# Differential attention and sparse FFN on eight cores: Q evicted to a staging tile and laid out by GpSimd

## The chip, the cores and the metric

One Trainium2 chip, all eight of its cores. Each core computes 1024 of the 8192 tokens through the whole layer, with no exchange between cores. The metric is the device time in microseconds of the slowest core.

## The reference

One pre-norm transformer layer on x of 8192 x 2048 (fp32):

```
x = x + attn(layernorm(x))
x = x + ffn(layernorm(x))

attn: q, k = split(x @ Wq.T) * 64**-0.5, split(x @ Wk.T)      # 2 sets of 16 heads of 64
      v    = x @ Wv.T                                          # 16 heads of 128
      att  = softmax(einsum('bnqd,bnkd->bnqk', q, k))          # per token n: 32 heads x 32 heads
      diff = att[:, :, :16, :16] - lam * att[:, :, 16:, 16:]
      out  = einsum('bnah,bhnd->bnad', diff, v), rms-normed per head, * (1 - LAM_INIT)
      return out @ Wo.T + bo
ffn:  h = silu(x @ w_gate) * (x @ w_up);  keep the 2 largest of every 4 of h;  return h @ w_down
```

The attention mixes the heads of one token with each other, never two tokens. So its matrices are small: for each token, queries of 16 + 16 heads against keys of 32 heads, over 64 features.

## The kernel before

**Tiling.** A core's 1024 tokens are two halves of 512. Features lie on the 128 partitions (activations `act[hf]` are 16 chunks of 128 features by 512 tokens), weights come in tiles of 128 x 2048 bf16 through eight slots `ws`, loaded by SyncE in the order of use. Every product is a "dense block": 16 accumulating matmuls of 128 x 512 into one of three PSUM banks `pd` (L411; L401 for V, which has tokens on the partitions). A block may start when the bank used three blocks before has been emptied.

**Order.** One list, `BLOCKS`, orders all blocks, and every engine walks through it: V, Q, K of half 0 (16 blocks each); then half 1 with Q and K in turn (`q`, `k`, `q`, `k`, ...), then its V; the Wo blocks; and the FFN blocks (gate, up, down). Small work is attached to block numbers. Four LayerNorm blocks of 128 tokens are worked inside the Q blocks of half 0 (`LN1_AT`): their x tiles for b = 6 and 7 are loaded from GpSimd's queue (L293).

**Q and K.** Block i of Q gives, for head i, 128 features (two sets of 64) by 512 tokens. ScalarE evicts it (L510). K goes into `kt[hf]` with the layout (token, head): 512 elements, one every 32 bytes. Q goes into `qt[hf]` with the layout (token parity, head, token pair): two runs of 256 adjacent elements, read from PSUM with a step of two.

**Attention.** A unit u is 64 tokens; units 0 to 7 are half 0 and are worked while half 1's Q and K blocks run, units 8 to 15 during the FFN of half 0. The block numbers are in `BASE`: logits(u) follows block 2 + 4u of half 1's Q/K blocks for u < 8, values(u) come 4 and 6 blocks later. GpSimd's queue fetches for each unit, in this order and two blocks ahead of the logits: three transfers of keys from `kt` to `kd[u % 2]` (L301 to L303, the first for 128 partitions, the others swap the two sets of 64), then the V gather from DRAM to `v4[u % 2]` (L308; the profile calls the tile v). The fetch of unit u waits for the logits of u-2, its gather for the values of u-2.

logits(u) is 64 small matmuls with 64 weight loads (L360). Each takes a pair of tokens: 64 rows (one feature set) by 32 columns (2 tokens x 16 heads of Q) as weights, 64 columns of K as moving operand. Four output strips of 32 partitions and two halves of the rows make eight tiles of the array:

```python
q = qt[u // 8][:, :].rearrange("p (x r) -> p r x", x=2 * H)
pair = 32 * (u % 8) + t // 2
ins = e.matmul(lg[32 * tp:32 * tp + 32, 512 * s + 64 * g:512 * s + 64 * (g + 1)],
               q[rows, pair], kv[rows, t:t + 2], start=True, stop=True)
```

The 32 weight columns of a pair are thus 256 elements (512 bytes) apart. After that VectorE subtracts the row maximum, ScalarE takes the exponential, VectorE makes the weights, TensorE the values, and a normalised result goes back into `act`.

**GpSimd** computes nothing but two memsets at the start (L281); it issues V stores (L288), the x loads, the fetches and the gathers, and half of the output stores.

Of the kernel before, what the change touches and what calls it, by code (L numbers as in the profile page):

```python
# [9 lines left out]
BF16 = mybir.dt.bfloat16  # L10
U16 = mybir.dt.uint16
AF = mybir.ActivationFunctionType
# [5 lines left out]
H = 16  # L18
# [25 lines left out]
def dense_blocks():  # L44

    qkv = [[(k, 0, i) for k in "vqk" for i in range(NCH)],
           [(k, 1, i) for i in range(NCH) for k in "qk"] + [("v", 1, i) for i in range(NCH)]]
    o = [[("o", hf, i) for i in range(NCH)] for hf in range(2)]
    f = [ffn_blocks(hf) for hf in range(2)]
    return qkv[0] + qkv[1][:-8] + o[0] + qkv[1][-8:] + f[0][:-10] + o[1] + f[0][-10:] + f[1]  # L50


BLOCKS = dense_blocks()
# [50 lines left out]
def build_program():  # L104
# [20 lines left out]
    def place(name, cols, dt, at=None):  # L125
        size = cols * (4 if dt == F32 else 2)
        off = top[0] if at is None else at
        if at is None:
            top[0] += -(-size // 32) * 32
        return nc.alloc_sbuf_tensor_at(name, [128, cols], dt, offset=off)  # L130
# [3 lines left out]
    qt, kt = [None] * 2, [None] * 2  # L134
# [45 lines left out]
    lex = place("lex", 2, F32)  # L180
    lnl = place("lnl", 1, F32)
    cm = place("cm", 4, F32)

    pd = [stk.enter_context(nc.psum_tensor("pd%d" % k, [128, 512], F32)) for k in range(3)]
    lg = stk.enter_context(nc.psum_tensor("lg", [128, 1024], F32))
# [3 lines left out]
    def sem(name):  # L189
        return stk.enter_context(nc.semaphore(name))  # L190
# [7 lines left out]
    l1_cast, l1_sq, l1_mm, l1_m2 = sem("ln1_cast"), sem("ln1_square"), sem("ln1_sums"), sem("ln1_mean2")  # L198
    l1_var, l1_log, l1_rs, l1_cen, l1_ap = (sem("ln1_var"), sem("ln1_log"), sem("ln1_rstd"), sem("ln1_centred"),
                                            sem("ln1_applied"))  # L200
    v_ev, qk_ev = sem("v_evicted"), sem("qk_evicted")
    v_st = [sem("v_stored%d" % k) for k in range(4)]
    kd_in = [sem("kd_in%d" % k) for k in range(2)]
    v4_in = [sem("v4_in%d" % k) for k in range(2)]
# [12 lines left out]
    def emptied(n):  # L217
        signal = left_bank[BLOCKS[n][0]]
        return signal, sum(1 for m in range(n + 1) if left_bank[BLOCKS[m][0]] is signal)

    def w_slot(w):
        return ws[w % NSLOT]
# [24 lines left out]
    with nc.Block("main") as blk:  # L247
# [30 lines left out]
        @blk.gpsimd  # L278
        def _(e):
            for k in range(2):  # L280
                e.memset(bd[k][:, :], 0.0).then_inc(a_bd, 1)  # L281
            stored = 0
            for n, (kind, hf, i) in enumerate(BLOCKS):
                if kind == "v":
                    q, tb = i // 4, i % 4
                    t0 = HALF * hf + 128 * tb
                    e.wait_ge(v_ev, stored + 1)
                    e.dma_start(vd[t0:t0 + 128, 512 * q:512 * (q + 1)], vtk[stored % 4][:, :]).then_inc(v_st[stored % 4], 16)  # L288
                    stored += 1
                for b in (6, 7):  # L290
                    if n == LN1_AT[b] - 4:
                        e.wait_ge(l1_ap, b - 1)
                        e.dma_start(xs_of(b), x_d[b]).then_inc(x_in[b], 16)  # L293
                for u in range(16):
                    if n == BASE[u] - 2:
                        ah = u // 8
                        sl = slice(1024 * (u % 8), 1024 * (u % 8 + 1))
                        e.wait_ge(qk_ev, 32 * (ah + 1))
                        if u >= 2:
                            e.wait_ge(a_lg, u - 1)  # L300
                        e.dma_start(kd[u % 2][:, 0:1024], kt[ah][:, sl]).then_inc(kd_in[u % 2], 16)  # L301
                        e.dma_start(kd[u % 2][0:64, 1024:2048], kt[ah][64:128, sl]).then_inc(kd_in[u % 2], 16)
                        e.dma_start(kd[u % 2][64:128, 1024:2048], kt[ah][0:64, sl]).then_inc(kd_in[u % 2], 16)  # L303
                        for k in range(4):
                            e.wait_ge(v_st[k], 64 * (ah + 1))
                        if u >= 2:
                            e.wait_ge(a_pv, 2 * (u - 1))
                        e.dma_start(v4[u % 2][:, :].rearrange("p (g d) -> p g d", g=8),  # L308
                                    vd.rearrange("(u g t) (h d) -> u (t h) g d", u=16, g=8, t=8, h=H)[u]
                                    ).then_inc(v4_in[u % 2], 16)  # L310
                if n == BASE[15] + 2:
                    e.wait_ge(a_lg, 16)
                    e.wait_ge(kd_in[1], 48 * 8)
                    for b in range(4):
                        e.dma_start(x1[1][:, 2048 * b:2048 * (b + 1)], x_d[4 + b]).then_inc(xr_in, 16)
                if kind == "d" and hf == 0 and i >= 48:
                    co = i - 48
                    e.wait_ge(yad, 48 + co + 1)
                    e.dma_start(y_d[0, co].rearrange("p (b t) -> p b t", b=4), x1_chunk(0, co)).then_inc(y_out[0], 16)
# [3 lines left out]
        def _(e):  # L323
# [22 lines left out]
                ins.then_inc(l2_mm, 1)  # L346

            def logits(u):
                q = qt[u // 8][:, :].rearrange("p (x r) -> p r x", x=2 * H)
                kv = kd[u % 2][:, :].rearrange("p (j t h) -> p t j h", j=2, t=64, h=H)  # L350
                e.wait_ge(kd_in[u % 2], 48 * (u // 2 + 1))
                if u >= 1:
                    e.wait_ge(a_exp, u)
                for g in range(8):
                    for s in range(2):
                        rows = slice(64 * s, 64 * s + 64)
                        for tp in range(4):
                            t = 8 * g + 2 * tp
                            pair = 32 * (u % 8) + t // 2
                            ins = e.matmul(lg[32 * tp:32 * tp + 32, 512 * s + 64 * g:512 * s + 64 * (g + 1)],  # L360
                                           q[rows, pair], kv[rows, t:t + 2], start=True, stop=True)
                ins.then_inc(a_lg, 1)

            def values(u, k):
# [70 lines left out]
        def _(e):  # L435
# [53 lines left out]
            for n, (kind, hf, i) in enumerate(BLOCKS):  # L489
                if n == 0:  # L490
                    ln1_square(3)
                    ln1_rstd(2)
                if n == 1:
                    ln1_rstd(3)
                if kind == "v":
                    e.wait_ge(blk_mm, n + 1)
                    if evicted_v >= 4:
                        e.wait_ge(v_st[evicted_v % 4], 16 * (evicted_v // 4))
                    e.activation(vtk[evicted_v % 4][:, :], pd[n % 3][:, :], AF.Copy  # L499
                                 ).then_inc(v_ev, 1)  # L500
                    evicted_v += 1
                if kind in "qk":
                    if kind == "q":
                        dst = qt[hf][:, :].rearrange("p (s h r) -> p h s r", s=2, h=H)[:, i]
                        src = pd[n % 3][:, :].rearrange("p (r s) -> p s r", s=2)
                    else:
                        dst = kt[hf][:, :].rearrange("p (t h) -> p h t", h=H)[:, i]
                        src = pd[n % 3][:, :]
                    e.wait_ge(blk_mm, n + 1)
                    e.activation(dst, src, AF.Copy).then_inc(qk_ev, 1)  # L510
                if kind == "o":
                    e.wait_ge(l2_x1, 16 * hf + i + 1)
                    if i >= 2:
                        e.wait_ge(l2_add, 34 * hf + 2 * (i - 1))
                    if i < 2 and hf == 1:
                        e.wait_ge(l2_mm, 1)
                    e.activation(sq2[i % 2][:, :].rearrange("p (b t) -> p b t", b=4), x1_chunk(hf, i), AF.Square  # L517
                                 ).then_inc(l2_sq, 1)
                if kind == "g":
                    gi = 64 * hf + i  # L520
                    e.wait_ge(blk_mm, n + 1)
                    if gi >= 2:
                        e.wait_ge(hid, gi - 1)
                    e.activation(gs[gi % 2][:, :], pd[n % 3][:, :], AF.Silu  # L524
                                 ).then_inc(silu, 1)
                if after_wo(n, 2) is not None:
                    ln2_rstd(after_wo(n, 2))
                for b in (4, 5, 6, 7):
                    if n == LN1_AT[b]:
                        ln1_square(b)  # L530
                    if n == LN1_AT[b] + 2:
                        ln1_rstd(b)
                for u, k in parts_at(n, "meansq"):
                    att_rstd(u, k)
                for u, k in parts_at(n, "values"):
                    att_square(u, k)
                for u, _ in parts_at(n, "exp"):
                    att_exp(u)
# [291 lines left out]
```

## Time and profile before

| | us |
|---|---|
| median of 3 runs | 1846.75 (1846.57 to 1846.91) |
| profiled execution, device time | 1846.9 |
| its span on the slowest core (0) | 1845.3 (cores: 1843.5 to 1845.3) |
| granted TensorE clock, as a share of 2.4 GHz | 0.999 to 1.000 |
| busy: TensorE matmul / VectorE / ScalarE / GpSimd | 1810.3 / 711.7 / 363.0 / 75.3 |

PE is TensorE's matmuls, PEld its weight loads, DVE VectorE, ACT ScalarE, POOL GpSimd, SP SyncE. Durations of single matmuls and loads include their way through the array and overlap each other; how fast they follow one another is read from the busy union or from start to start. L360 is line 360 of the kernel before. The ends of matmuls are modelled. The chain of work that ended last is followed back from the last instruction, at each step to what released it.

### The profile page before, as it was taken

What the parts mean: (1) busy time and instruction counts of PE and PEld (TensorE: products, weight loads), DVE (VectorE), ACT (ScalarE), POOL (GpSimd) and SP (SyncE); (2) the same over time, 40 slices, a digit from 0 to 9 for tenths busy, and PEclk for the clock granted to TensorE, in tenths of its full rate; (3) what the DMA queues carried; (4) which work ended last, traced back from release to release, by engine and by line L of the source; (5) the groups of instructions that cost most, each with busy time, mean ns of one, the idle gap of its engine ahead of it and who ended that gap; (6) DMA issues with size and microseconds to landing.
All of it is one profiled execution on the core that took longest, in us unless ns stands there. A gap on an engine that the chain in (4) does not pass through costs nothing.

```text
span 1845.3 us, 25272 instructions; the slowest of 8 cores (1843.5 to 1845.3 us)
## 1 busy us (share of the span) xinstructions
PE 1810.3 (98%) x9461; PEld 844.3 (46%) x9640; DVE 711.7 (39%) x1068; ACT 363.0 (20%) x447; POOL 75.3 (4%) x124
## 2 busy tenths in 40 slices
PE   5999999999999999999999999999999999999999
PEld 3454444444444444444444444444444444444444
DVE  4030155354545453454243335443343143323411
ACT  3135566312322321221200001000000000000000
POOL 0100111002000000000000000100000000000000
PEclk9999999999999999999999999999999999999999
DMA  7564666456545445444744454644444444444445
GB/s 248 191 216 145 195 180 178 147 171 188 176 163 163 164 154 166 161 152 148 232 158 148 150 192 160 194 156 153 149 157 151 149 157 151 149 156 152 150 156 150
DMA packets 91221, 308.05 MB, mean 167 GB/s; under 512 B 10464, under 2 KB 18912, under 8 KB 89568
## 3 DMA queue, kind: packets, MB, share of 16 engines
q1 hardware_dynamic: 83328, 279.16, 46.8%
q0 software_dynamic: 7776, 27.27, 4.8%
q8 instruction: 80, 1.31, 0.3%
q14 instruction: 37, 0.30, 0.1%
HBM read 285.42 MB, written 12.58 MB: 161 GB/s over the span
## 4 chain that ended last, share of the span: by engine, by line
PE 96%; DVE 1%; DMA 1%; issue 1%; ACT 0%; SPq 0%; DVEq 0%; ACTq 0%
PE pd L411 88%; PE pd L401 6%; DMA ws<-wv 1%; PE lg L360 1%; PE po L371 0%; PE pm L379 0%; PE lg L333 0%; PE lg L336 0%; PE po L333 0%; PE pm L336 0%; ACT L474 0%; DVE xbb L557 0%; SPq L256 0%; SPq L264 0%; DVE mhl L668 0%
## 5 line engine op out<-in xcount | busy, mean ns | idle before, releaser
L411 PE MATMUL pd<-act,ws 128*128 128x512 bf16 x5507 | 1215.3, 379 | 8.1 <-issue 2.1
L411 PEld LDWEIGHTS pd<-act,ws 128*128 128x128 bf16 x5632 | 549.0, 98 | 656.6
L411 PE MATMUL pd<-hid,ws 128*128 128x512 bf16 x2006 | 442.7, 379 | 3.4 <-DVE x1A L737 0.7
L411 PEld LDWEIGHTS pd<-hid,ws 128*128 128x128 bf16 x2048 | 199.7, 98 | 242.6 <-issue 3.8
L727 DVE TENSOR_TENSOR hid<-gs,pd 128x512 bf16<-128x512 f32 x128 | 90.7, 708 | 481.1 <-PE pd L411 458.6
L524 ACT ACTIVATE gs<-pd 128x512 f32<-128x512 f32 x128 | 76.5, 598 | 768.9 <-PE pd L411 749.7
L401 PE MATMUL pd<-ws,act 128*128 128x512 bf16 x501 | 112.7, 381 | 6.3 <-DMA ws<-wv 4.5
L737 DVE TENSOR_TENSOR x1B<-x1B,pd 128x512 f32<-128x512 f32 x64 | 43.6, 687 | 152.2 <-PE pd L411 143.8
L737 DVE TENSOR_TENSOR x1A<-x1A,pd 128x512 f32<-128x512 f32 x64 | 44.2, 700 | 108.0 <-PE pd L411 105.1
L401 PEld LDWEIGHTS pd<-ws,act 128*128 128x128 bf16 x512 | 49.8, 98 | 65.4 <-issue 7.0
L645 DVE TENSOR_TENSOR act<-po,rso 128x512 bf16<-128x512 f32 x32 | 34.1, 1065 | 86.8 <-ACT rso L478 86.6
L610 DVE TENSOR_REDUCE amx<-lg 128x32 f32<-128x1024 f32 x16 | 19.8, 1240 | 71.2 <-PE lg L360 71.2
L524 ACT ACT_TABLE_LOAD x20 | 25.7, 1283 | 79.5 <-PE pd L411 76.6
L510 ACT ACTIVATE kB<-pd 128x512 bf16<-128x512 f32 x16 | 37.4, 2339 | 19.4 <-PE pd L411 19.4
L510 ACT ACTIVATE kA<-pd 128x512 bf16<-128x512 f32 x16 | 37.4, 2335 | 19.6 <-PE pd L411 19.6
L517 ACT ACTIVATE sq<-x1B 128x512 f32<-128x512 f32 x16 | 10.1, 632 | 125.7 <-DVE x1B L713 125.7
L499 ACT ACTIVATE vtk<-pd 128x512 bf16<-128x512 f32 x32 | 19.1, 596 | 74.9 <-PE pd L401 74.9
L556 DVE TENSOR_TENSOR vra<-lg,m2a 128x128 f32<-128x128 f32 x4 | 1.2, 292 | 78.1 <-ACT m2a L446 78.1
L470 ACT ACTIVATE sqo<-po 128x512 bf16<-128x512 f32 x32 | 20.2, 633 | 53.0 <-PE po L371 53.0
L464 ACT ACTIVATE ex<-lg 128x1024 bf16<-128x1024 f32 x16 | 16.4, 1025 | 69.9 <-DVE lg L614 69.8
L639 DVE STREAM_TRANSPOSE bd<-dm 32x256 bf16<-32x256 bf16 x64 | 27.9, 436 | 5.7 <-DVE dm L632 3.4
L474 ACT ACTIVATE pm<-pm,cst_s 128x512 f32<-128x512 f32 x32 | 25.3, 789 | 11.9 <-PE pm L379 11.8
(101 smaller groups left out, 767.7 us busy)
## 6 DMA issues: line engine op xcount, KB each, us to landing
ws<-wg SPq DMA_DIRECT2D x128, 512.0 KB, 3.4
ws<-wu SPq DMA_DIRECT2D x128, 512.0 KB, 3.4
ws<-wd SPq DMA_DIRECT2D x128, 512.0 KB, 3.4
ws<-wv SPq DMA_DIRECT2D x32, 512.0 KB, 4.2
ws<-wq SPq DMA_DIRECT2D x32, 512.0 KB, 4.5
ws<-wk SPq DMA_DIRECT2D x32, 512.0 KB, 3.4
ws<-wo SPq DMA_DIRECT2D x32, 512.0 KB, 3.8
x1A<-x SPq DMA_DIRECT2D x4, 1024.0 KB, 13.4
```

The lines of the kernel that those rows point to most:

```text
L401: ins = e.matmul(bank[:, :], act[hf][:, tok:tok + 128], w_slot(w)[:, 512 * (c % 4):512 * (c % 4 + 1)], start=(c == 0), stop=(c == NCH - 1))
L411: ins = e.matmul(bank[:, :], w_slot(w)[:, 128 * c:128 * (c + 1)], rhs, start=(c == 0), stop=(c == NCH - 1))
L470: e.activation(sqo[:, :], po[k][:, :], AF.Square).then_inc(a_sq, 1)
L474: e.activation(pm[:, :], pm[:, :], AF.Ln, bias=eps_col).then_inc(a_log, 1)
L499: e.activation(vtk[evicted_v % 4][:, :], pd[n % 3][:, :], AF.Copy).then_inc(v_ev, 1)
L510: e.activation(dst, src, AF.Copy).then_inc(qk_ev, 1)
L524: e.activation(gs[gi % 2][:, :], pd[n % 3][:, :], AF.Silu).then_inc(silu, 1)
L610: e.tensor_reduce(amx[:, :], l3, AX.X, ALU.max).then_inc(a_mx, 1)
L639: e.transpose(bd[u % 2][rows, :].rearrange("p (g c) -> p g c", g=8)[:, :, 32 * tp:32 * tp + 32], dm[rows, :].rearrange("p (g c) -> p g c", ...
L645: e.tensor_tensor(act[u // 8][:, :].rearrange("p (h t) -> p h t", h=H)[:, :, t0:t0 + 32], po[k][:, :].rearrange("p (t h) -> p h t", h=H), ...
L727: e.tensor_tensor(hid_chunk(q, s), gs[gi % 2][:, :], bank[:, :], ALU.mult).then_inc(hid, 1)
L737: e.tensor_tensor(x1_chunk(hf, co), x1_chunk(hf, co), bank[:, :].rearrange("p (b t) -> p b t", b=4), ALU.add).then_inc(yad, 1)
```

## The change

ScalarE writes each Q block unchanged into one of two new staging tiles `qst` of 512 bf16. GpSimd copies it from there into `qt[hf]`, now with the layout (token, head) that K has, so the 32 weight columns of a token pair are adjacent. The values are the same, and so are the rows of the logits. A new semaphore `q_lay` counts the copies. ScalarE waits with block k for the copy of block k-2, and logits(u) for all 16 copies of its half. The copy stands in GpSimd's queue at its block's place in `BLOCKS`, ahead of whatever else that block number has there (the x loads, the fetches).

```diff
+    qst = [place("qst%d" % k, 512, BF16) for k in range(2)]
+    def qk_count(n):
+        return sum(1 for m in range(n + 1) if BLOCKS[m][0] in "qk")
...
 (GpSimd, in its walk through the blocks, behind the V store)
+                if kind == "q":
+                    e.wait_ge(qk_ev, qk_count(n))
+                    e.tensor_copy(qt[hf][:, :].rearrange("p (t h) -> p h t", h=H)[:, i], qst[i % 2][:, :]
+                                  ).then_inc(q_lay, 1)
...
 (TensorE, logits)
-                q = qt[u // 8][:, :].rearrange("p (x r) -> p r x", x=2 * H)
+                q = qt[u // 8]
                 e.wait_ge(kd_in[u % 2], 48 * (u // 2 + 1))
+                e.wait_ge(q_lay, 16 * (u // 8 + 1))
...
-                            pair = 32 * (u % 8) + t // 2
+                            col = (64 * (u % 8) + t) * H
-                                           q[rows, pair], kv[rows, t:t + 2], start=True, stop=True)
+                                           q[rows, col:col + 32], kv[rows, t:t + 2], start=True, stop=True)
...
 (ScalarE, eviction)
+                    k = 16 * hf + i
                     if kind == "q":
-                        dst = qt[hf][:, :].rearrange("p (s h r) -> p h s r", s=2, h=H)[:, i]
-                        src = pd[n % 3][:, :].rearrange("p (r s) -> p s r", s=2)
+                        dst = qst[k % 2][:, :]
+                        if k >= 2:
+                            e.wait_ge(q_lay, k - 1)
...
-                    e.activation(dst, src, AF.Copy).then_inc(qk_ev, 1)
+                    e.activation(dst, pd[n % 3][:, :], AF.Copy).then_inc(qk_ev, 1)
```

## Rows read from the trace of the kernel before

**Rows 1.** Page: busy time by engine; the chain by engine and by line.
```profile
PE 1810.3 (98%) x9461; PEld 844.3 (46%) x9640; DVE 711.7 (39%) x1068; ACT 363.0 (20%) x447; POOL 75.3 (4%) x124
...
PE 96%; DVE 1%; DMA 1%; issue 1%; ACT 0%; SPq 0%; DVEq 0%; ACTq 0%
PE pd L411 88%; PE pd L401 6%; DMA ws<-wv 1%; PE lg L360 1%; PE po L371 0%; PE pm L379 0%; PE lg L333 0%; PE lg L336 0%; PE po L333 0%; PE pm L336 0%; ACT L474 0%; DVE xbb L557 0%; SPq L256 0%; SPq L264 0%; DVE mhl L668 0%
```

**Rows 2.** Groups by line and shape: busy us, mean ns | idle before, its releasers.
```profile
L411 PE MATMUL pd<-act,ws 128*128 128x512 bf16 x5507 | 1215.3, 379 | 8.1 <-issue 2.1 <-ACT qB L510 0.2
L411 PEld LDWEIGHTS pd<-act,ws 128*128 128x128 bf16 x5632 | 549.0, 98 | 656.6
...
L371 PE MATMUL po<-bd,v 128*128 128x128 bf16 x128 | 12.4, 219 | 0.0
...
L360 PE MATMUL lg<-kd,qA 64*32 64x64 bf16 x512 | 9.0, 273 | 0.0
...
L360 PEld LDWEIGHTS lg<-kd,qA 64*32 64x32 bf16 x512 | 8.1, 225 | 1.1 <-issue 0.4
...
L281 POOL MEMSET bd<- 128x1024 bf16 x2 | 1.8, 952 | 0.4 <-POOLq L105 0.4
```

**Rows 3.** Timeline, TensorE around the logits of units 0 and 2: start us, us.
```profile
213.29 0.97 PEld L360 LDWEIGHTS lg<-kd,qA 64*32 64x32 bf16 x64 [0.42 <-issue]
213.29 1.08 PE L360 MATMUL lg<-kd,qA 64*32 64x64 bf16 x64
...
214.53 13.76 PE L411 MATMUL pd<-act,ws 128*128 128x512 bf16 x62 [0.16 <-ACT qB L510]
...
244.29 1.15 PE L360 MATMUL lg<-kd,qA 64*32 64x64 bf16 x64
245.60 3.40 PE L411 MATMUL pd<-act,ws 128*128 128x512 bf16 x15 [0.16 <-issue]
```

**Rows 4.** Timeline, ScalarE: the last K eviction of half 0, then two Q evictions.
```profile
203.10 2.33 ACT L510 ACTIVATE kA<-pd 128x512 bf16<-128x512 f32 x1 [1.12 <-PE pd L411]
206.55 0.60 ACT L510 ACTIVATE qB<-pd 128x512 bf16<-128x512 f32 x1 [1.12 <-PE pd L411]
...
237.07 0.59 ACT L510 ACTIVATE qB<-pd 128x512 bf16<-128x512 f32 x1
```

**Rows 5.** Timeline, GpSimd's queue in both halves.
```profile
106.80 0.65 POOL L293 DMA_DIRECT2D xsb<-x  x1 [19.69 <-DVE act L561]
...
206.01 0.54 POOL L301 DMA_DIRECT2D kd<-kA  x1 [86.74 <-ACT kA L510]
...
207.08 0.53 POOL L303 DMA_DIRECT2D kd<-kA  x1
...
237.58 0.94 POOL L308 DMA_DIRECT2D v<-vd  x1 [21.00 <-PE po L371]
```

**Rows 6.** Landing of L303: unit 0; units 3 to 7; six of half 1. Then x loads.
```profile
DMA to landing us min/median/max: 5.4/5.4/5.4
...
DMA to landing us min/median/max: 5.1/5.5/6.2
...
DMA to landing us min/median/max: 2.7/3.5/4.5
...
xsb<-x POOLq DMA_DIRECT2D x2, 1024.0 KB, 6.9
```

**Rows 7.** Timeline, ScalarE in the Q blocks of half 0.
```profile
88.83 0.60 ACT L510 ACTIVATE qA<-pd 128x512 bf16<-128x512 f32 x1 [2.80 <-PE pd L411]
92.28 0.60 ACT L510 ACTIVATE qA<-pd 128x512 bf16<-128x512 f32 x1 [2.85 <-PE pd L411]
...
107.88 0.60 ACT L510 ACTIVATE qA<-pd 128x512 bf16<-128x512 f32 x1 [1.05 <-PE pd L411]
113.19 0.60 ACT L510 ACTIVATE qA<-pd 128x512 bf16<-128x512 f32 x1 [4.71 <-PE pd L411]
...
124.05 1.90 ACT L440 ACTIVATE sqb<-xsb 128x2048 bf16<-128x2048 f32 x1
```

More of the change, by code:

```diff
@@ L200, in build_program @@
                                             sem("ln1_applied"))
-    v_ev, qk_ev = sem("v_evicted"), sem("qk_evicted")
+    v_ev, qk_ev, q_lay = sem("v_evicted"), sem("qk_evicted"), sem("q_laid")
     v_st = [sem("v_stored%d" % k) for k in range(4)]
@@ L502, in _ @@
                 if kind in "qk":
+                    k = 16 * hf + i
                     if kind == "q":
-                        dst = qt[hf][:, :].rearrange("p (s h r) -> p h s r", s=2, h=H)[:, i]
-                        src = pd[n % 3][:, :].rearrange("p (r s) -> p s r", s=2)
+                        dst = qst[k % 2][:, :]
+                        if k >= 2:
+                            e.wait_ge(q_lay, k - 1)
                     else:
                         dst = kt[hf][:, :].rearrange("p (t h) -> p h t", h=H)[:, i]
-                        src = pd[n % 3][:, :]
                     e.wait_ge(blk_mm, n + 1)
-                    e.activation(dst, src, AF.Copy).then_inc(qk_ev, 1)
+                    e.activation(dst, pd[n % 3][:, :], AF.Copy).then_inc(qk_ev, 1)
                 if kind == "o":
```

## Prediction

> **What bounds the kernel now.** I read the page first, for shares and for the chain that ended last. The reader is to see that TensorE is busy 98% of the span and makes up 96% of the chain, while GpSimd is busy 4% [rows 1]. So the only things that move the time are instructions on TensorE that get shorter, and waits that TensorE does not have today. The page also says which part of TensorE the change touches: the logits (L360) are 1% of the chain [rows 1]. The groups by line and shape come next: 64 small matmuls and 64 weight loads per unit, sixteen units; the eight of the first half of the tokens make 9.0 us of matmul, the other eight as much [rows 2]. Then the timelines. TensorE's runs a unit's logits right behind a dense block with no wait, and the next block starts 1.24 to 1.31 us after the logits start (213.29 to 214.53, 244.29 to 245.60) [rows 3]: sixteen units cost about 20.4 us, and only a share of that is to be had. ScalarE's timeline gives the time at which each Q block leaves PSUM [rows 4], GpSimd's the order of its queue [rows 5], and the landing times say how long the transfers behind it take [rows 6].
>
> **What is removed.** The weights of a logits matmul are 32 columns 512 bytes apart, after the change 32 adjacent ones. Its moving operand, its shape and its count stay. What is the load worth? A load of 128 adjacent columns shows 98 ns; a load of these 32 shows 225 ns on average [rows 2], so something costs more per column here, the stride or the queue of eight tiles (two row halves by four output strips). For the bounds I need a price per column: a matmul of 512 columns shows 379 ns and one of 128 shows 219 ns [rows 2], so 160 ns for 384 columns, 0.417 ns each. If the 64 loads of a unit pass one after another at that rate, they take 64 x 32 x 0.417 = 0.85 us; the unit shows 0.97 us of loads [rows 3], and adjacent columns give at most 0.12 us. If instead each tile does its load and its matmul in turn beside the seven others, a unit is 8 rounds of load plus matmul, (32 + 64) x 0.417 = 40 ns each without a penalty, 0.32 us against 1.08 us: at most 0.76 us. The bounds of the gain are 0 and 16 x 0.76 = 12 us. I take 0.06 us a unit, 1 us in all, because the one-after-another sum already accounts for nearly all of the 0.97 us.
>
> The Trainium skill, "TensorE: Matmul & The Clock Gate", section "LDWEIGHTS (loading the stationary operand)", says that a load costs its number of columns whatever else, which would make the gain nothing. The Trainium skill, "SBUF — State Buffer", section "Door 1: The DMA port swizzle", says that an access which moves to a new 16-byte line each time pays a penalty, which would make it real; no row here separates the two.
>
> ScalarE writes Q in one run of 512 instead of runs of 256, and reads PSUM straight instead of with a step of two. An eviction as it is takes 0.60 us [rows 4]. Even if it became shorter, a dense block of 3.45 us hides it whole, and without that cover it would be worth at most 0.6 us a block; I price it at nothing.
>
> **What is added.** 32 copies of 128x512 bf16 on GpSimd, which read straight and write one element in every 32 bytes. No GpSimd row shows such a copy. Its rate from below: the memset of 1024 elements shows 952 ns, so 512 elements 0.48 us [rows 2]. The nearest row in what it writes is ScalarE's K eviction, the same 512 elements into the same pattern: 2.33 us, where the Q eviction with long runs takes 0.60 us [rows 4]. The source differs (PSUM there), the writes do not, and 1.74 us of the 2.33 comes with the writes. I take 2.3 us; a GpSimd that is twice as slow as ScalarE at it, 4.7 us, is the upper bound.
>
> The Trainium skill, "GPSIMD Engine Reference", section "Elementwise — side-by-side cycle accounting", has a one-input loop of 512 elements at about 0.77 us; by that the sum below would come out with no wait at all (0.5 + 0.8 + 5.1 is just the 6.4 us that there are). Against it stands the page "SBUF — State Buffer" of the Trainium skill, same section, with its 16-byte lines, and with its rule the ScalarE rows agree: 2.33 us against 0.60 us.
>
> **Half 0, where the copies come thick.** Q blocks leave every 3.45 us (88.83, 92.28) [rows 7]. ScalarE may write a staging tile when the copy two blocks back is done, so TensorE's bank is late only if a copy takes over 3.45 us. At 2.3 us nothing is late. Behind the copies of blocks 5 and 8 stand the loads of x blocks 6 and 7 (L293). The first goes out at 106.80 now and would at 107.88 + 0.60 + 0.5 + 2.3 = 111.3, landing 6.9 us later at 118.2; the square that needs it starts at 124.05 [rows 5 to 7]. The second moves as far, and its square comes 12 us behind the first. Nothing is lost, the cover is near 6 us; without it each microsecond of lateness would be one on TensorE, whose sums of that block follow the square.
>
> **Half 1, where the order of GpSimd's queue bites.** Now GpSimd has no work between the K fetches of a unit and the next, so it runs ahead: right behind the gather for unit 2, at 237.58, it sends the fetches of kd for unit 3, while the logits of unit 2 themselves run only at 244.29 and those of unit 3 one unit (15.9 us) later [rows 3, 5]. After the change the program order binds: kd(u), L301 to L303, stands behind the copy of Q block 2u of half 1, and this block leaves PSUM only two dense blocks ahead of logits(u). The time that remains, from the end of that eviction to the start of the logits: 207.15 to 213.29 for unit 0 (6.14 us) and 237.67 to 244.29 for unit 2 (6.62 us) [rows 3, 4]; the other six repeat the pattern between these two. Mean 6.4 us.
>
> What has to fit into it:
> - GpSimd's pick-up behind ScalarE: the last kA eviction ends at 205.43 (203.10 + 2.33) and the fetch starts at 206.01: 0.58 us [rows 4, 5]. I take 0.5 us.
> - the copy, 2.3 us (0.48 to 4.7).
> - from the start of the first fetch to the landing of the third. The third starts 1.07 us behind the first (206.01, 207.08) and lands 2.7 to 4.5 us after that, median 3.5 us, when nothing of GpSimd's is in flight (units 10 to 15), and 5.1 to 6.2 us, median 5.5 us, where the V gather (L308) goes ahead of it; in unit 0, with the gather and another unit's fetches right behind, it took 5.4 us [rows 5, 6]. After the change the gather follows (its wait, the values of unit u-2, is over by then). So between 3.8 and 6.5 us; I take 5.1 us, nearer the quiet median (4.6 us), because what follows takes less from the fetch than what goes ahead.
>
> 0.5 + 2.3 + 5.1 = 7.9 us against 6.4: TensorE waits 1.5 us in each of 8 units, 12 us. Bounds of one unit: nothing (0.5 + 0.48 + 3.8 fits) and 0.6 + 2.6 (a copy 0.3 us slower than ScalarE's eviction) + 6.5 - 6.14 = 3.6 us, 28 us in all. Units 8 to 15 pay nothing: their fetches stand behind no copy, and all of Q is laid out long before unit 8. The gather itself, now issued at about 242 instead of 237.58 for unit 2, has over 15 us: the values that read it come four dense blocks behind the logits of 244.29 [rows 3, 5]. VectorE's and ScalarE's attention steps keep their distance to the logits, as all are paced by TensorE's blocks.
>
> **Sum.** +12 - 1 = +11 us against the profiled execution's own time, 1846.9 us (span 1845.3 us and 1.6 us around it), which is 0.15 us above the median of the runs shown: 1858 us.
>
> **The rivals.**
> - *A (my forecast): kd late.* For: the queue order and the 6.4 us are facts of the program and the trace. Against: two of the three terms are bounded, not seen. Own range 1851 to 1872. Chance 0.62.
> - *B: no wait and no gain.* Copy and landing together stay under 5.9 us, and the loads were not held up by their stride, or a small wait and a small gain cancel. 1844 to 1850. Chance 0.14.
> - *C: faster.* The mechanism is the weight load at L360: if the stride is what makes it slow, half of the way to the 0.76 us bound or more, 0.45 us a unit, comes back in 16 units, 7 us; 1840 us. It decides where the wait per unit of half 1 stays under 0.4 us, that is, a copy of under 1.2 us at a landing of 5.1. For: 225 ns for 32 columns beside 98 ns for 128. Against: eight are in the queue at once. Chance 0.15.
> - *D: the copy itself is the bound.* At 4.7 us ScalarE waits for its staging tile: sixteen Q blocks of half 0 come every 4.8 us instead of every 3.45 us, 22 us more, of which the four LayerNorm sums between them (1.86 us each: 107.88 to 113.19 is 5.31 us [rows 7]) give back 7, +15 us, and half 1 waits 0.5 + 4.7 + 5.1 - 6.4 = 3.9 us in 8 units, +31 us: 1893 us. It begins above 3.45 us. Chance 0.09.
>
> **Numbers.** Time 1858 us, that of A. The range 1842 to 1876 us takes in A's bounds (28 us on top gives 1875) and B, and most of C; it leaves out D and the far end of C, under 2 in 10. About 0.2% (3.7 us) is what a measurement of this kernel tells from no change. Faster: C, 0.15. Same: B, 0.14. Slower: A and D, 0.71.
>
> **What would show it.** In the trace after: idle time of TensorE ahead of L360 in units 0 to 7, ended by the kd transfers, about 1.5 us each and none in units 8 to 15; kd of unit u issued directly behind a GpSimd copy of 2.3 us; logits units still 1.1 to 1.3 us long; no wait of ScalarE on the copies; x blocks 6 and 7 loaded 4 to 5 us later with no wait behind. I am wrong if the copy takes a third of what I took, if fetches land in under 4 us behind it, or if the logits shrink to 0.7 us.

## The result, and the profile after

| | before | changed kernel |
|---|---|---|
| median, us | 1846.66 | 1872.18 |
| profiled execution, us (span of its slowest core) | 1846.9 (1845.3) | 1872.2 (1870.7) |
| spans of the eight cores, us | 1843.5 to 1845.3 | 1859.7 to 1870.7 |
| granted clock of the cores | 0.999 to 1.000 | 0.995 to 0.998 |

The ratio is 1.0131 (95% interval 1.0117 to 1.0144): slower, in the forecast direction and inside the range, but by 25 us where I had forecast 11. Medians and ratios, here and below, leave out the executions in which the cores of one die run at a much lower clock than the others (one of four of the changed kernel, 2103.9 us).

The page of the changed kernel, for [rows 1]: busy time; the chain by engine and by line; the new copies (core 2, the slowest).

```profile
PE 1811.9 (97%) x9461; PEld 839.4 (45%) x9640; DVE 713.1 (38%) x1068; ACT 359.9 (19%) x447; POOL 150.0 (8%) x156
...
PE 91%; DMA 3%; issue 2%; DVE 2%; ACT 1%; POOL 0%; SPq 0%; DVEq 0%; POOLq 0%; ACTq 0%
PE pd L420 84%; PE pd L410 6%; DMA kd<-kA 2%; DMA ws<-wv 1%; PE lg L369 1%; DVE xbb L557 0%; DVE xbb L567 0%; ACT qst L520 0%; PE pm L388 0%; PE po L380 0%; POOL kd L310 0%; POOL kd L309 0%; PE pm L344 0%; PE po L341 0%; PE lg L344 0%
...
L296 POOL COPY qB<-qst 128x512 bf16<-128x512 bf16 x16 | 37.5, 2347 | 141.1 <-ACT qst L520 141.1
L296 POOL COPY qA<-qst 128x512 bf16<-128x512 bf16 x16 | 41.9, 2618 | 27.8 <-ACT qst L520 27.8
```

TensorE's share of the chain fell from 96% to 91%; the fetches kd<-kA are now 2% of it. A copy takes 2.35 us in half 1, the price taken from ScalarE's K eviction, and 2.62 us on average in half 0, where some copies meet VectorE (e5 below).

TensorE's timeline of the changed kernel (start us, length us), for [rows 3]; L369 is L360 of before:

```profile
108.39 1.08 PE L341 MATMUL po<-xbb,ones_s 128*128 128x128 bf16 x16 [2.09 <-DVE xbb L557]
...
220.40 0.68 PE L369 MATMUL lg<-kd,qA 64*32 64x64 bf16 x64 [2.81 <-DMA kd<-kA]
221.29 15.45 PE L420 MATMUL pd<-act,ws 128*128 128x512 bf16 x62 [0.22 <-issue]
...
258.28 0.68 PE L369 MATMUL lg<-kd,qA 64*32 64x64 bf16 x64 [2.25 <-DMA kd<-kA]
259.17 5.08 PE L420 MATMUL pd<-act,ws 128*128 128x512 bf16 x15 [0.21 <-issue]
...
278.24 0.68 PE L369 MATMUL lg<-kd,qA 64*32 64x64 bf16 x64 [2.75 <-DMA kd<-kA]
279.13 3.40 PE L420 MATMUL pd<-act,ws 128*128 128x512 bf16 x15 [0.21 <-issue]
```

Four things are to be seen. The logits of units 0 to 7 wait for kd, 1.6 to 2.8 us each. The logits themselves shrank from 1.08 to 0.68 us, and the next block starts 0.89 us behind their start instead of 1.24 to 1.31. The same 15 matmuls behind them take 5.08 us after unit 2 and 3.40 us after unit 3: the clock fell. And a sum of LayerNorm waits 2.09 us for VectorE; a second one, at 143.12, waits 1.71 us.

GpSimd's queue around unit 2, for [rows 5], and the third fetch of all eight units of half 0 (on core 3), for [rows 6]:

```profile
249.29 2.38 POOL L296 COPY qB<-qst 128x512 bf16<-128x512 bf16 x1 [9.39 <-ACT qst L520]
251.25 0.56 POOL L309 DMA_DIRECT2D kd<-kA  x1
...
252.32 0.53 POOL L311 DMA_DIRECT2D kd<-kA  x1
252.84 0.94 POOL L316 DMA_DIRECT2D v<-vd  x1
```

```profile
L311 POOL DMA_DIRECT2D kd<-kA x8: 526/526/526, 214.1 to 340.2; - x8
...
DMA to landing us min/median/max: 4.9/5.3/5.7
```

And the clock, in three stretches behind the logits of units 0 and 1 (the column before the last two is the granted clock as a share of 2.4 GHz):

```profile
222.00:225.00 3.00, 3.00 (x9) 1.07 (x8) 1.86 (x3) 0.83 (x1) 0.00 (x0) 0.50 0.02 5
225.00:231.00 6.00, 6.00 (x29) 2.65 (x28) 4.49 (x9) 3.15 (x3) 0.35 (x1) 0.97 0.26 94
...
241.00:244.00 3.00, 3.00 (x13) 1.14 (x11) 1.80 (x3) 0.90 (x1) 0.00 (x0) 0.76 0.02 5
```

Behind a wait of 2.8 us the engine runs at 1.2 GHz for some 3 us: 9 matmuls start in the 3 us from 222 on. Over the whole execution the dense blocks are busy 8.4 us longer than the 1215.3 us of [rows 2]:

```profile
L420 PE MATMUL pd<-act,ws 128*128 128x512 bf16 x5507 | 1223.7, 381 | 9.2 <-issue 3.4
```

**Where the 25 us are, on core 2.** Waits for kd +18.7 us in eight units. LayerNorm sums +3.8 us. The logits, 16 x 0.39 = 6.2 us less. These make +16.3 us; the slowest span rose by 25.4 (core 2's own by 27.0, from 1843.7). Of the remaining 9 us, 8.4 are the clock, by the busy time of the dense blocks above; the mean clock of 0.995 says much the same, (1 - 0.995) x 1871 = 9.4 us. Core 6, the fastest, has 16.0 us of waits for kd and a clock of 0.998 and ends at 1859.7. The waits vary little from core to core (15.3 to 18.7 us), what the clock costs varies more (1.5 to 8.4 us by the busy time of the dense blocks), and the slowest core sets the time.

### The profile page after: what moved, and what is told of

Its sections match the earlier page's. It is cut to its first block, busy times and chain, and to the rows that moved or that the text cites. A ratio compares the mean times of both kernels' runs of the same rounds, so it can differ in the third digit from the quotient of the medians.

```text
span 1870.7 us, 25382 instructions; the slowest of 8 cores (1859.7 to 1870.7 us)
## 1 busy us (share of the span) xinstructions
PE 1811.9 (97%) x9461; PEld 839.4 (45%) x9640; DVE 713.1 (38%) x1068; ACT 359.9 (19%) x447; POOL 150.0 (8%) x156
## 3 DMA queue, kind: packets, MB, share of 16 engines
q8 instruction: 80, 1.31, 0.3%
## 4 chain that ended last, share of the span: by engine, by line
PE 91%; DMA 3%; issue 2%; DVE 2%; ACT 1%; POOL 0%; SPq 0%; DVEq 0%; POOLq 0%; ACTq 0%
PE pd L420 84%; PE pd L410 6%; DMA kd<-kA 2%; DMA ws<-wv 1%; PE lg L369 1%; DVE xbb L557 0%; DVE xbb L567 0%; ACT qst L520 0%; PE pm L388 0%; PE po L380 0%; POOL kd L310 0%; POOL kd L309 0%; PE pm L344 0%; PE po L341 0%; PE lg L344 0%
## 5 line engine op out<-in xcount | busy, mean ns | idle before, releaser
L296 POOL COPY qB<-qst 128x512 bf16<-128x512 bf16 x16 | 37.5, 2347 | 141.1 <-ACT qst L520 141.1
L296 POOL COPY qA<-qst 128x512 bf16<-128x512 bf16 x16 | 41.9, 2618 | 27.8 <-ACT qst L520 27.8
L327 POOL DMA_DIRECT2D y<-x1A x16 | 11.4, 719 | 293.7 <-DVE x1A L747 289.7
L473 ACT ACTIVATE ex<-lg 128x1024 bf16<-128x1024 f32 x16 | 16.4, 1024 | 88.3 <-DVE lg L624 88.2
L292 POOL DMA_DIRECT2D vd<-vtk x32 | 17.5, 546 | 185.3 <-ACT vtk L508 185.3
```

Source lines behind the costliest of these rows:

```text
L296: e.tensor_copy(qt[hf][:, :].rearrange("p (t h) -> p h t", h=H)[:, i], qst[i % 2][:, :]).then_inc(q_lay, 1)
```

## The experiments

Each kernel's edit is against the changed kernel unless it is said otherwise. Waits and blocks are TensorE's.

| | edit | time, us | ratio to before (95%) | waits for kd, us a core | waits of LayerNorm sums, us |
|---|---|---|---|---|---|
| changed kernel | | 1872.2 | 1.0131 (1.0117, 1.0144) | 15.3 to 18.7 | 3.8 |
| e1 | fetches before the copy | 1845.6 | 0.9993 (0.9983, 1.0003) | 0 | 3.9 |
| e2 | half 0 laid out by ScalarE | 1871.2 | 1.0140 (1.0119, 1.0162) | 15.8 to 18.7 | 4.9 |
| e3 | gather two blocks later | 1864.4 | 1.0095 (1.0079, 1.0111) | 13.3 to 16.1 | 3.8 |
| e4 | all laid out by ScalarE | 1847.0 | 1.0001 (0.9991, 1.0011) | 0.7 at most | 4.8 |
| e5 | e1, copy after the cast | 1840.4 | 0.9966 (0.9950, 0.9982) | 0.1 at most | 0 |
| e6 | e1, sums a block later | 1842.5 | 0.9975 (0.9964, 0.9987) | 0.1 at most | 1.7 |
| e7 | waits filled with matmuls | 1865.7 | 1.0131 (1.0058, 1.0205) | 1.2 to 5.9 + 15.5 filled | 3.8 |
| e8 | before, columns 8 bytes apart | 1841.6 | 0.9969 (0.9956, 0.9982) | 0 | 0 |
| e9 | a quarter of half 1's Q/K weights | 1858.1 | 1.0060 (1.0040, 1.0080) | 7.1 to 9.3 | 3.8 |
| e10, e11, e12 | before, columns 16, 32, 128 bytes apart | 1842.3, 1842.4, 1843.7 (one execution each) | | 0 to 0.3 | 0 |

**e1, the fetches before the copy.**

```diff
-                if kind == "q": <wait, copy>          # behind the V store
...
+                if kind == "q": <wait, copy>          # last in the block's place of the queue
```

> The copy stands last in its block's place of GpSimd's queue, behind the fetches and the x loads; nothing else differs from the changed kernel. Theory 1 (the kd transfers are late because they stand behind the copy): the 18.7 us of waits ahead of L369 go, and with them the clock losses of the dense blocks behind them; left are the two LayerNorm waits (3.8 us) and the shorter logits (-6 us): 1844 to 1848 us. Rival (32 copies on GpSimd hold up VectorE and the fetches wherever they stand): over 1855 us.

```profile
219.86 0.55 POOL L305 DMA_DIRECT2D kd<-kA  x1
...
232.51 2.35 POOL L326 COPY qB<-qst 128x512 bf16<-128x512 bf16 x1 [4.49 <-ACT qst L520]
```

That is its GpSimd queue: the fetch for unit 1 leaves 12 us ahead of that unit's logits (231.84). All waits for kd are gone, all eight clocks are back at 0.999 to 1.000, and the time is 1845.6 us, where theory 1 had it. The same 32 copies run as before, 2.36 us each. So some 27 us of the changed kernel hang on one question of order: what stands ahead of the copy in GpSimd's queue. (The x loads moved ahead of it too, but no wait stood behind them in the changed kernel.) What it does not show is a version clearly better than before: 3.9 us of LayerNorm waits eat most of the 6 us that the logits gain.

**e2, half 0 by ScalarE; e4, both halves.**

```diff
-                        dst = qst[k % 2][:, :]
+                        dst = qt[hf][:, :].rearrange("p (t h) -> p h t", h=H)[:, i]   # e2: hf == 0 only
...                             # GpSimd's copy and the waits of the logits follow
```

> ScalarE writes half 0 of Q straight into the new layout, GpSimd copies half 1 only, in the place of the change. Theory 1 with theory 2 (the copies of half 0 block VectorE's casts and these make the two LayerNorm sums wait): the two waits of 2.09 and 1.71 us go and the kd waits stay: 1865 to 1869 us. Rival to theory 2 (the LayerNorm waits come from the later x loads or from the order of the blocks): the waits stay, 1869 to 1872 us.

> No GpSimd copy at all: ScalarE evicts Q straight into the new layout in one instruction, as K (2.34 us instead of 0.60). If ScalarE still keeps up: only the shorter logits are left (0.39 us in each of 16 units), 1840 to 1842 us. Rival (in half 1 ScalarE has four evictions of 2.34 us and 5.5 us of attention work in the 15.9 us of a unit and comes late with banks or exponentials): over 1850 us.

Neither came as its theory had it: e4's time lies between its two bands, and e2's 1871.2 us lies in the band of the rival, though not for the rival's reason. Without a copy in half 0 VectorE's casts took 1.22 us again, but the waits of the sums did not vanish, they changed owner. The four sums in e2 (core 0):

```profile
96.65 1.05 PE L341 MATMUL lg<-xbb,ones_s 128*128 128x128 bf16 x16 [0.94 <-ACT sqb L452]
...
110.67 1.05 PE L341 MATMUL po<-xbb,ones_s 128*128 128x128 bf16 x16 [1.71 <-ACT sqb L452]
...
130.83 1.05 PE L341 MATMUL lg<-xbb,ones_s 128*128 128x128 bf16 x16 [0.95 <-ACT sqb L452]
...
144.41 1.05 PE L341 MATMUL po<-xbb,ones_s 128*128 128x128 bf16 x16 [1.28 <-ACT sqb L452]
```

A Q eviction of 2.35 us stands ahead of the square that the sum needs, 4.9 us in all on every core. So e2 can't tell what VectorE's long casts cost in the changed kernel; it shows how little room half 0 has: a sum comes one dense block (3.45 us) behind its square and its cast. In half 1 ScalarE did keep up (e4: no wait there but one of 0.7 us on one core), against the rival; the 4.8 us of waits in half 0 take most of the 6 us that the logits gain, and the last 1 us or so is not accounted for.

**e3, the gather two blocks later.**

```diff
+                    if n == BASE[u]:
+                        ah = u // 8
                         for k in range(4): <waits, V gather>
```

> The changed kernel with the V gather of a unit issued two blocks behind its three fetches instead of right behind them. If the gather is what stretches the fetches: first start to third landing falls from 6.1-6.7 us to about 4.6 us (what units 10 to 15 show), the wait per unit from 2.3 us to 0.5 us, 1854 to 1860 us. Rival (the weight loads and the 64-partition transfers set it): landings and time unchanged, 1868 to 1872 us.

On core 3 the third fetch lands 4.8 us after its start instead of 5.3, over all cores the last of the three 6.1 us after the first one's start instead of 6.3. The wait per unit falls by 0.1 to 0.3 us, not by 1.8. The gather is not what stretches the fetches. Yet the time fell by 8 us, to 1864.4, which is in neither band. The mean over the eight cores fell by only 4 us: 1.8 us of waits, and about 2 us of clock by the mean clocks (a loss of 4 us where the changed kernel has 6). The rest is that no core lost as much clock as the worst one of the changed kernel.

**e9, lighter weight loads** (in half 1's Q and K blocks; V's tiles, loaded from unit 6 on, are whole).

```diff
+                if kind in "qk" and BLOCKS[TILES[w][2]][1] == 1:
+                    e.dma_start(w_slot(w)[:, 0:512], w_dram[kind][i][:, 0:512]).then_inc(w_in[w % NSLOT], 16)
+                else: <the whole tile, as before>
```

> The changed kernel, loading only a quarter of each Q and K weight tile of half 1 (the rest of the slot keeps older weights, so that part of the computation is other than the reference's). If the weight loads in the same window are what stretches the three fetches: first start to last landing 4.5 to 5 us instead of 6.3 us, the wait per unit from 2.1 to under 0.8 us, 1855 to 1861 us. Rival (the transfers' own length, two of them over half of the partitions): landings 6 us or more, time within 3 us of the changed kernel.

Five of the logits of units 0 to 7 on core 3, and the third fetch there: six of units 0 to 5, then one behind:

```profile
216.67 0.68 PE L372 MATMUL lg<-kd,qA 64*32 64x64 bf16 x64 [0.79 <-DMA kd<-kA]
232.26 0.68 PE L372 MATMUL lg<-kd,qA 64*32 64x64 bf16 x64 [0.71 <-DMA kd<-kA]
...
295.56 0.68 PE L372 MATMUL lg<-kd,qA 64*32 64x64 bf16 x64
313.36 0.68 PE L372 MATMUL lg<-kd,qA 64*32 64x64 bf16 x64 [2.27 <-DMA kd<-kA]
331.11 0.68 PE L372 MATMUL lg<-kd,qA 64*32 64x64 bf16 x64 [2.19 <-DMA kd<-kA]
```

```profile
DMA to landing us min/median/max: 3.0/3.4/3.8
...
DMA to landing us min/median/max: 5.4/5.4/5.4
```

With a quarter of the weights in the window, first start to last landing is 4.1 to 5.3 us on every core in units 0 to 4, and with whole tiles again, in units 6 and 7, 5.9 to 7.1 us, in one and the same run. So the weight loads beside them stretched the fetches, as expected. They are not the whole of it: in the FFN, where whole tiles are loaded too and the DMA traffic is no lighter (155 to 188 GB/s, 148 to 178 in half 1's Q and K blocks), the fetches of units 10 to 15 land 3.7 to 6.3 us after their first start in the kernel before (all cores) and 4.0 to 7.2 us in the changed kernel. Why some of these are short is not shown.

**e5, the copy after the cast; e6, the sums later.** Both start from e1.

```diff
+                    for b in (4, 5, 6, 7):                      # e5, in GpSimd's queue ahead of the copy
+                        if n == LN1_AT[b]:
+                            e.wait_ge(l1_cast, b + 1)
...
-                    if n == LN1_AT[b] + 1:  ln1_sums(b)         # e6; rstd and apply likewise
+                    if n == LN1_AT[b] + 2:  ln1_sums(b)
```

> The kernel with the fetches first, and in half 0 GpSimd begins the copy of a Q block on which a LayerNorm cast also falls only when VectorE has done that cast. Theory 2 (a copy that has started holds VectorE's cast off until it ends): casts 1.22 us again instead of 3.4, the two LayerNorm waits of 3.9 us in all gone, 1840 to 1842 us. Rival (these waits come from something else in half 0): unchanged, 1844 to 1847 us.

> The kernel with the fetches first, and the LayerNorm sums of x blocks 4 to 7 (with their rstd and apply) one dense block later; the casts still meet the copies. If all that is left to pay is that the sums come due before the blocked casts end: no wait ahead of the sums, casts still 3.4 us, 1840 to 1842 us. Rival (a longer LayerNorm chain comes due later for the Q blocks of half 1 or the next cast): 1844 us or more.

First the changed kernel, ahead of the wait at 108.39: VectorE's apply and cast, GpSimd's copies.

```profile
103.49 1.23 DVE L571 TENSOR_TENSOR act<-xbb,rsa 128x2048 bf16<-128x2048 bf16 x1 [0.17 <-DVE xbb L567]
103.67 3.28 POOL L296 COPY qA<-qst 128x512 bf16<-128x512 bf16 x1 [1.06 <-ACT qst L520]
104.64 3.39 DVE L557 CAST xbb<-xsb 128x2048 bf16<-128x2048 f32 x1
...
107.13 3.11 POOL L296 COPY qA<-qst 128x512 bf16<-128x512 bf16 x1 [0.18 <-ACT qst L520]
```

Then e5 at the same place (core 7):

```profile
105.66 1.22 DVE L560 CAST xbb<-xsb 128x2048 bf16<-128x2048 f32 x1
...
107.01 2.38 POOL L329 COPY qA<-qst 128x512 bf16<-128x512 bf16 x1 [3.39 <-DVE xbb L560]
```

In the changed kernel the two take turns. Three casts meet a copy so, 3.38 to 3.42 us each, and two of them have a sum waiting behind. The copy that meets a running apply is longer by 0.9 us; the cast that meets a running copy ends 1.08 us behind its end (106.95 to 108.03), as if only then begun, and takes 3.39 us. With the copy held back in e5, these two casts take 1.22 us and the copy behind 2.38, the sums wait nowhere, and the time falls by 5.2 us against e1 to 1840.4 us (the waits were 3.9 of it; the rest is not accounted for). The third cast (at 117.48 on core 7) runs well before its sum is due, so the edit does not keep it from a copy begun at 116.92: it takes 3.49 us again, but no sum waits. Theory 2 holds.

e6 did something else than expected. It was to leave the collisions and give them room, but it moves the apply too, and the next cast stands behind the apply on VectorE:

```profile
108.28 1.22 DVE L557 CAST xbb<-xsb 128x2048 bf16<-128x2048 f32 x1
...
139.15 3.38 DVE L557 CAST xbb<-xsb 128x2048 bf16<-128x2048 f32 x1
...
142.89 1.05 PE L341 MATMUL po<-xbb,ones_s 128*128 128x128 bf16 x16 [1.67 <-DVE xbb L557]
```

The cast at 108.28 no longer meets a copy and the wait behind it is gone. The one at 139.15 is later by as much as its sum, meets a copy begun at 139.00, and its 1.7 us stay. So e6 (1842.5 us, 0.5 us above the band expected) says nothing on how much room a blocked cast needs.

**e7, the waits filled.**

```diff
+                if u >= 1:                                  # this wait stood behind the two of kd and q_lay
+                    e.wait_ge(a_exp, u)
+                if u < 8:
+                    for _ in range(9):
+                        e.matmul(lg[:, 0:512], ones[:, 0:128], act[1][:, 0:512], start=True, stop=True)
                 e.wait_ge(kd_in[u % 2], 48 * (u // 2 + 1))
...
```

> The changed kernel, with nine matmuls of 128x512 that nothing uses (1.94 us) ahead of the wait for kd in units 0 to 7: TensorE works through most of each wait instead of standing still. Theory 3 (the waits also cost clock in the dense blocks behind them): waits plus filling stay at 15 to 19 us a core, but the granted clock goes back to 0.999 and the time falls to 1861 to 1865 us. Rival (waits cost only their own length): 1869 to 1873 us.

Core 2 from 205 to 350 us, the changed kernel first, then e7:

```profile
205.00:350.00 145.00, 124.83 (x1004) 59.22 (x1017) 62.13 (x96) 75.17 (x77) 53.23 (x48) 0.95 0.54 161
```

```profile
205.00:350.00 145.00, 139.76 (x1167) 67.01 (x1181) 67.56 (x104) 77.31 (x80) 54.65 (x48) 1.00 0.55 164
```

Waits and filling make 16.7 to 21.4 us a core, so TensorE is late by no less than before. In the profiled execution the clock is 0.999 to 1.000 on every core, and the median is 6.5 us lower, at 1865.7 us, 0.7 us above the band expected. Three of the four times lie between 1865.0 and 1866.4, but the fourth is 1887.6 us, and the interval contains that of the changed kernel. So theory 3 is shown by the clock of the cores, not by the ratio, and 6 to 7 us as the price of the clock on the slowest core is an estimate from the three.

**e8, e10, e11, e12: the distance of the weight columns.** From the kernel before, with no GpSimd copy: ScalarE writes Q in groups of G token pairs, so that the 32 columns of a pair are G elements apart (G = 4, 8, 16, 64; before 256, the change 1).

```diff
-                        dst = qt[hf][:, :].rearrange("p (s h r) -> p h s r", s=2, h=H)[:, i]
-                        src = pd[n % 3][:, :].rearrange("p (r s) -> p s r", s=2)
+                        dst = qt[hf][:, :].rearrange("p (b s h g) -> p h b s g", s=2, h=H, g=G)[:, i]
+                        src = pd[n % 3][:, :].rearrange("p (b g s) -> p b s g", g=G, s=2)
...
-                q = qt[u // 8][:, :].rearrange("p (x r) -> p r x", x=2 * H)
+                q = qt[u // 8][:, :].rearrange("p (b x g) -> p b g x", x=2 * H, g=G)
-                                           q[rows, pair], kv[rows, t:t + 2], start=True, stop=True)
+                                           q[rows, pair // G, pair % G], kv[rows, t:t + 2], start=True, stop=True)
```

> The kernel before (no GpSimd copy), ScalarE writes Q so that the 32 weight columns of a pair are 4 elements (8 bytes) apart, in runs of 4 elements. If what held up the load is that each column lies in another stretch of memory: logits block 0.68 us as with adjacent columns, minus 6 us, 1841 to 1844 us with an eviction of 1 to 1.5 us. If only strictly adjacent columns are fast: block 1.05 us, 1847 us or more.

> As the kernel with columns 4 elements apart, now 8 elements (16 bytes). If the load pays once a column is 16 bytes or more from the next: block near 1.05 us already here. If the price grows slowly with the distance: between 0.70 and 1.05 us. Evictions 0.60 us.

> Columns 16 elements (32 bytes) apart. If each column in a 16-byte stretch of its own is what costs: block 1.05 us, span as before the change (1843 to 1846 us). If only far distances cost (512 bytes as before): block 0.70 us, 1838 to 1840 us.

> Columns 64 elements (128 bytes) apart. If the price stops growing at 16 or 32 bytes: the same block as there, 1.05 us. If it goes with the distance: between that of 32 bytes and 1.05 us.

The loads of half 1's logits on core 1 (busy us, mean ns), for G = 256 (before), 64, 16, 8, 4 and 1 (changed kernel), each from its own profile:

```profile
L360 PEld LDWEIGHTS lg<-kd,qB 64*32 64x32 bf16 x512 | 8.1, 226 | 3.4 <-issue 3.4
```

```profile
L360 PEld LDWEIGHTS lg<-kd,qB 64*32 64x32 bf16 x512 | 6.5, 192 | 3.4 <-issue 3.4
```

```profile
L360 PEld LDWEIGHTS lg<-kd,qB 64*32 64x32 bf16 x512 | 5.3, 143 | 3.4 <-issue 3.4
```

```profile
L360 PEld LDWEIGHTS lg<-kd,qB 64*32 64x32 bf16 x512 | 5.3, 141 | 3.4 <-issue 3.4
```

```profile
L360 PEld LDWEIGHTS lg<-kd,qB 64*32 64x32 bf16 x512 | 4.7, 106 | 3.5 <-issue 3.4
L510 ACT ACTIVATE qB<-pd 128x512 bf16<-128x512 f32 x16 | 9.5, 595 | 4.2 <-PE pd L411 4.1
```

```profile
L369 PEld LDWEIGHTS lg<-kd,qA 64*32 64x32 bf16 x512 | 4.7, 89 | 18.7 <-issue 18.6
```

From the start of a unit's logits to the start of the next block, the same core, the distances in bytes: 2: 0.68 us; 8: 0.70; 16: 0.73; 32: 0.73; 128: 0.85; 512: 1.05. "1.05 us already at 16 bytes" (e10) is refuted, and so is that a 16-byte stretch for each column is all that costs (e11's first guess): its block is 0.73 us. But the price does not grow evenly either. A load takes 106 ns at 8 bytes, where two columns share 16 bytes, 141 at 16 and 143 at 32, where none do, and then grows on, to 192 at 128 and 226 at 512. So there may be a part of about 35 ns for a 16-byte stretch of its own; the larger part comes beyond 32 bytes, and what makes it is not shown. Runs of 4 elements, 8 bytes, cost ScalarE nothing: 0.595 us, where single elements cost 2.34. Columns 512 bytes apart seem to cost ScalarE something too: in half 1 of the kernel before, each Q eviction that ran beside a unit's logits took 0.90 to 1.38 us instead of 0.60, and with columns 128 bytes apart or less none did (that the loads are the cause is not tested otherwise). e8 needs no staging tile, no copy and no wait, and takes 1841.6 us. It, e5 and e6 are the versions whose interval lies below that of the kernel before; the intervals of the three overlap.

## Why the prediction was right or wrong

The mechanism of my likeliest case was right. Fetches late behind the copy in units 0 to 7 and nowhere else, the 2.3 us copy, no wait of ScalarE for a staging tile, and none for the x loads (they left 2.3 and 6.2 us later on core 0): all is in the trace, and e1 shows it by taking the cause away. But one of my own signs of being wrong came too, logits of 0.7 us. What failed is the sum, in two terms that were mis-sized and two that it did not have.

- **"0.5 + 2.3 + 5.1 = 7.9 us against 6.4".** Measured on core 2, unit 2: from the eviction's end (249.16) 0.13 us to the copy, 1.96 us from its start to the first fetch, which is issued before the copy ends, together 2.1 us where I had 2.8; then 6.6 us to the landing of the third fetch where I had 5.1; then 0.4 us to the logits, a term that I had left out. 9.1 us. The waits are 15.3 to 18.7 us a core, not 12. The step that failed is "nearer the quiet median (4.6 us), because what follows takes less from the fetch than what goes ahead". The order of the gather was worth 0.2 us (e3); the weight loads beside the fetches were worth 1.7 (e9, units 0 to 4: 4.7 us on average for 6.3). The 4.6 us were also read on one core; over all cores units 10 to 15 took 3.7 to 6.3 us, and not one of the first eight units less than 5.4. Unit 0 of before, 6.5 us with the gather behind, was the one row that had the new order, and I kept it as a bound.
- **"I take 0.06 us a unit, 1 us in all".** The logits gained 0.37 to 0.39 us in each of 16 units, 6 us. Loads one after another at the price of a matmul column explained 0.85 of 0.97 us, and I let a sum that fits stand for a cause; now 64 loads with their matmuls pass in 0.68 us. e8, e10, e11 and e12 show what was wrong: the same 32 columns cost by their distance. The Trainium skill, "TensorE: Matmul & The Clock Gate", section "LDWEIGHTS (loading the stationary operand)", prices a load by its number of columns; the traces disagree, with 89 to 226 ns for the same 32 columns. The Trainium skill, "SBUF — State Buffer", section "Door 1: The DMA port swizzle", has a penalty for each access that moves to a new 16-byte line; the traces agree up to 32 bytes (106 ns at 8, 141 at 16, 143 at 32) and not beyond, where 512 bytes cost 226.
- **Half 0, "At 2.3 us nothing is late".** I looked for ScalarE and for the x loads and not for who else needs GpSimd's way to SBUF. Each of three casts that met a copy took 3.4 us for 1.22, and two sums, with one dense block of room, waited 3.8 us (e5). The Trainium skill, "SBUF — State Buffer", section "Who interferes with whom", says it: a VectorE copy or cast in a two-port mode and a GpSimd instruction exclude each other for the whole instruction, whichever came first. Here the trace agrees, by 106.95 to 108.03 for the cast.
- **The clock, not in the sum at all.** I priced a wait at its length. The waits cost 1.5 to 8.4 us a core on top, as the dense blocks behind some of them ran at half clock (5.08 us for 3.40), and the median about 6.5 us (e7).

That the first two misses nearly cancel is luck: the gain that I missed (5 us) covers what I missed of the kd term (3 to 7 us). What is left of the error are the two costs without a term, 3.8 us and, on core 2, 8.4 us.

The other cases: C, faster, had the gain right (7 us against the 6 measured) and the wait wrong; e1 and e5 are what C becomes when the wait is gone. D did not come: the copy stays at 2.35 us, at most 3.3 us beside VectorE. The one-input loop of about 0.77 us in the Trainium skill, "GPSIMD Engine Reference", section "Elementwise — side-by-side cycle accounting", is not what a copy costs that writes every 32 bytes: 2.35 us here.

## What to carry to other kernels

Before you give work to an engine that also issues transfers, write down what stands behind it in its queue and how long that has until it is needed; here the same work one place later costs 27 us less. Look for a layout between the extremes: groups of four gave the matmuls nearly all of the gain and kept the eviction at its old price. A wait of TensorE costs more than its length, because the blocks behind it may run at half clock.

## What the runs showed of the hardware that I had not expected

- A weight load of 32 columns costs by their distance: 89 ns at 2 bytes, 106 at 8, 141 at 16, 143 at 32, 192 at 128, 226 at 512 (means, eight tiles in flight).
- ScalarE writes runs of 8 bytes as fast as one run of 1024 bytes (0.595 us), single bf16 elements every 32 bytes at 2.34 us, GpSimd the latter at 2.35 us.
- ScalarE's evictions of 0.60 us took 0.90 to 1.38 us where they ran beside logits with weight columns 512 bytes apart, and 0.60 us at 128 bytes or less.
- A VectorE cast of 1.22 us took 3.4 us when it met a GpSimd copy that had begun, and the copy up to 0.9 us more when it met VectorE at work.
- GpSimd issued a DMA 1.96 us after the start of a copy of 2.38 us, ahead of the copy's end.
- Waits of 1.6 to 2.8 us, every 18 us, brought TensorE's granted clock to 0.50 for some 3 us behind some of them and not behind others; matmuls that nothing uses, in their place, kept it at 1.00.
